# A feed-forward part with its two first norms in one operation and the second norm's inverse deviation applied to the output

## The diff under test

The layer norm of an already normalised row is put together with the norm before it: one subtraction and one product with (v (1 + e) + e^2)^-0.5 give `hn` from `y_in`, and `z`, its statistics and its place in the pipeline go. The inverse deviation of the norm over 1024 is no longer applied in `gn`, which now only subtracts the mean; with the weights' scale folded in (`inv_sq`), it multiplies the down projection's result in `out_sb`, in place of the scale alone. The leads and lags are shorter, the order of each engine's work in a round is another (the gelu comes first on ScalarE, the statistics first on VectorE, the bias matmuls and the up projection first on TensorE), the first calls stand at other slots, and `hn` has four buffers. The diff, with the old bodies of the `feed` functions left out:

```diff
-Y_LEAD, Z_LEAD, HN_LEAD, H_LEAD, PARTS_LEAD, YB_LEAD = 5, 4, 3, 2, 1, 3
-STATS_LAG, NORM_LAG, TURN_LAG, DOWN_LAG, OUT_LAG = 1, 2, 3, 4, 5
+Y_LEAD, HN_LEAD, YB_LEAD, H_LEAD = 4, 3, 3, 2
+TURN_LAG, DOWN_LAG, OUT_LAG = 2, 3, 3
-FEED_AT = {(STEPS - 1, 11): -5, (STEPS - 1, 13): -4, (STEPS, 1): -3, (STEPS, 5): -2, (STEPS, 6): -1, (STEPS, 7): 0,
-           (STEPS, 8): 1, (STEPS, 12): 2, (STEPS + 1, 0): 3}
-FEED_LATER = range(4, TILES_ALL + OUT_LAG)
+FEED_AT = {(STEPS - 1, 8): -4, (STEPS - 1, 12): -3, (STEPS, 5): -2, (STEPS, 6): -1, (STEPS, 9): 0,
+           (STEPS, 10): 1, (STEPS + 1, 0): 2}
+
+FEED_BESIDE_AT = {**{at: f for at, f in FEED_AT.items() if f != 1}, (STEPS, 13): 1}
+FEED_LATER = range(3, TILES_ALL + OUT_LAG)
...
-    return -Y_LEAD <= f < TILES_ALL + STATS_LAG
+    return -Y_LEAD <= f < TILES_ALL
...
+                dve.tensor_tensor(weights.inv_sq[:], w_scale[:, 1:2], w_scale[:, 1:2], ALU.mult)
...
-        half4, g1_sb, n1_sb = sb("half4", [P, QT]), sb("g1_sb", [P, DC]), sb("n1_sb", [P, DC])
-        g_stats, y_stats, z_stats = sb("g_stats", [P, 2, 2, 6]), sb("y_stats", [P, 2, 6]), sb("z_stats", [P, 2, 6])
-        mv, var, rstd, gbias = sb("f_mv", [P, 2, 3, 2]), sb("f_var", [P, 2, 3]), sb("f_rstd", [P, 2, 3]), sb("gbias", [P, 2])
+        half2, g1_sb, n1_sb = sb("half2", [P, 2]), sb("g1_sb", [P, DC]), sb("n1_sb", [P, DC])
+        g_stats, y_stats = sb("g_stats", [P, 2, 2, 6]), sb("y_stats", [P, 2, 6])
+        mv, var, rstd, neg_mean = sb("f_mv", [P, 2, 2, 2]), sb("f_var", [P, 2, 2]), sb("f_rstd", [P, 4, 2]), sb("neg_mean", [P, 2])
...
-        z, hn, ht_hi, ht_lo = sbf("z", [P, 2, D]), sbf("hn", [P, 2, D]), sbf("ht_hi", [P, 2, DC, P], F32R), sbf("ht_lo", [P, 2, DC, P], F32R)
+        hn, ht_hi, ht_lo = sbf("hn", [P, 4, D]), sbf("ht_hi", [P, 2, DC, P], F32R), sbf("ht_lo", [P, 2, DC, P], F32R)
...
-                    sp.wait_ge(z_ready, QT * (b - 1))
+                    sp.wait_ge(hn_ready, QT * (b - 1))
...
             def feed(f):
...
+                if f == -Y_LEAD:
+                    pool.wait_ge(half2_set, 1)
+                    for kind, m in TILES_IN:
+                        pool.wait_ge(tile_split[kind, m], B)
+                    pool.tensor_scalar(b1_parts[:], mask_raw[:], 0.0, 0.0, ALU.mult, ALU.mult).then_inc(b1_zeroed, 1)
+                if tile_ok(f, 0):
+                    if f == 0:
                         pool.wait_ge(vec_in, 48)
+                    pool.wait_ge(gn_ready, f + 1)
+                    wait_for(pool, g_turned, f - 1)
+                    pool.tensor_tensor(gm[:, f % 2], gn[:, f % 2], g2_row[:], ALU.mult).then_inc(gm_ready, 1)
+                if tile_ok(f, -H_LEAD):
+                    x = f + H_LEAD
                     pool.wait_ge(h_hi, x + 1)
                     pool.tensor_tensor(ht_lo[:, x % 2], ht[:, x % 2], ht_hi[:, x % 2].bitcast(F32),
                                        ALU.subtract).then_inc(h_lo, 1)
+                if stats_ok(f):
+                    pool.wait_ge(vared, stats_done(f))
+                    pool.tensor_tensor(rstd[:, f % 4], var[:, f % 2], half2[:], ALU.pow).then_inc(rstded, 1)
...
+                if tile_ok(f, 0):
+                    if f == 0:
+                        pe.wait_ge(exped, STEPS * SLOTS)
+                        pe.wait_ge(b1_in, 16)
+                    wait_for(pe, gelued, f - 1)
+                    for h in range(HALVES):
+                        pe.matmul(f_ps[:, f % 2, h * 512:(h + 1) * 512], weights.two_ones[:],
+                                  b1_parts[:, h * 512:(h + 1) * 512], start=True, stop=False)
+                    pe.wait_ge(h_lo, f + 1)
+                    for c in range(DC):
+                        for part_of_h in (ht_hi, ht_lo):
+                            for h in range(HALVES):
+                                last = pe.matmul(f_ps[:, f % 2, h * 512:(h + 1) * 512], part_of_h[:, f % 2, c],
+                                                 t1[:, c, h * 512:(h + 1) * 512], start=False,
+                                                 stop=c == DC - 1 and part_of_h is ht_lo)
+                    last.then_inc(up, 1)
                 if tile_ok(f, TURN_LAG):
...
-                        last = pe.transpose(h_ps[:, c * P:(c + 1) * P], hn[:, x % 2, c * P:(c + 1) * P], ident[:])
+                        last = pe.transpose(h_ps[:, c * P:(c + 1) * P], hn[:, x % 4, c * P:(c + 1) * P], ident[:])
...
                         take_chunk(at, dt, gt, jt)
-                    if (step(at), s) in FEED_AT:
-                        feed(FEED_AT[step(at), s])
+                    if (step(at), s) in FEED_BESIDE_AT:
+                        feed(FEED_BESIDE_AT[step(at), s])
             def feed(f):
+                if tile_ok(f, 0):
+                    if f == 0:
+                        units_are_over(act, "kv")
+                    wait_for(act, gn_ready, f - 1)
+                    act.wait_ge(up, f + 1)
+                    act.activation(act_out[:, f % 2], f_ps[:, f % 2], ACT.Gelu,
+                                   scale=weights.scale[:, 0:1]).then_inc(gelued, 1)
                 if tile_ok(f, -H_LEAD):
...
+                if tile_ok(f, TURN_LAG):
+                    x = f - TURN_LAG
+                    act.wait_ge(g_turned, x + 1)
+                    wait_for(act, down, x - 1)
+                    act.activation(gt_hi[:, x % 2], g_ps, ACT.Copy).then_inc(g_hi, 1)
+                if tile_ok(f, 0):
+                    act.wait_ge(negated, f + 1)
+                    wait_for(act, gm_ready, f - 1)
+                    act.activation(gn[:, f % 2], act_out[:, f % 2], ACT.Identity, bias=neg_mean[:, f % 2:f % 2 + 1],
+                                   scale=1.0).then_inc(gn_ready, 1)
             run_loop(act, body)
             for f in FEED_LATER:
...
-                    if (step(at), s) in FEED_AT:
-                        feed(FEED_AT[step(at), s])
+                    if (step(at), s) in FEED_BESIDE_AT:
+                        feed(FEED_BESIDE_AT[step(at), s])
             def feed(f):
                 q = f % 2
                 if f == -Y_LEAD:
                     dve.memset(mv[:], 1.0).then_inc(mv_set, 1)
                     dve.wait_ge(mv_set, 1)
                 if stats_ok(f):
                     if tile_ok(f, -Y_LEAD):
                         x = f + Y_LEAD
                         v = x // QT % 2
                         dve.wait_ge(y_in_s[v], 16 * (x // TILES + 1))
                         last = dve.bn_stats(y_stats[:, q], y_in[:, v, x % QT])
+                    if tile_ok(f, 0):
+                        dve.wait_ge(gelued, f + 1)
                         for h in range(2):
+                            last = dve.bn_stats(g_stats[:, q, h], act_out[:, f % 2, h * 512:(h + 1) * 512])
                     last.then_inc(stat, 1)
                     dve.wait_ge(stat, stats_done(f))
+                    if tile_ok(f, 0):
                         last = dve.bn_aggr(mv[:, q, 0], g_stats[:, q])
                     if tile_ok(f, -Y_LEAD):
                         last = dve.bn_aggr(mv[:, q, 1], y_stats[:, q])
                     last.then_inc(aggr, 1)
                     dve.wait_ge(aggr, stats_done(f))
+                    wait_for(dve, rstded, stats_done(f - 2))
+                    if tile_ok(f, 0):
+                        wait_for(dve, gn_ready, f - 1)
+                        dve.tensor_scalar(neg_mean[:, q:q + 1], mv[:, q, 0, 0:1], -1.0, None, ALU.mult).then_inc(negated, 1)
+                    dve.tensor_scalar(var[:, q, 0:1], mv[:, q, 0, 1:2], EPS, weights.inv_sq[:, 0:1], ALU.add, ALU.mult)
+                    dve.tensor_scalar(var[:, q, 1:2], mv[:, q, 1, 1:2], 1.0 + EPS, EPS * EPS, ALU.mult,
+                                      ALU.add).then_inc(vared, 1)
                 if tile_ok(f, TURN_LAG):
                     x = f - TURN_LAG
                     dve.wait_ge(g_hi, x + 1)
                     dve.tensor_tensor(gt_lo[:, x % 2], g_ps, gt_hi[:, x % 2].bitcast(F32),
                                       ALU.subtract).then_inc(g_lo, 1)
+                if tile_ok(f, -H_LEAD):
+                    x = f + H_LEAD
+                    dve.wait_ge(h_taken, x + 1)
+                    wait_for(dve, up, x - 1)
+                    dve.tensor_copy(ht_hi[:, x % 2], ht[:, x % 2]).then_inc(h_hi, 1)
+                if tile_ok(f, -HN_LEAD):
+                    x = f + HN_LEAD
+                    if x == 0:
+                        units_are_over(dve, "q")
+                    dve.wait_ge(rstded, stats_done(f - 1))
+                    wait_for(dve, h_turned, x - 3)
+                    dve.tensor_scalar(hn[:, x % 4], y_in[:, x // QT % 2, x % QT], mv[:, (f - 1) % 2, 1, 0:1],
+                                      rstd[:, (f - 1) % 4, 1:2], ALU.subtract, ALU.mult).then_inc(hn_ready, 1)
+                if tile_ok(f, OUT_LAG):
+                    x = f - OUT_LAG
+                    v, t = x // QT % 2, x % QT
+                    dve.wait_ge(down, x + 1)
```

(66 more changed lines are left out.)

## What the kernel has to compute

```python
x = x + xattn(layernorm(x), ctx_1024, ...)
x = x + ffn(layernorm(x), ...)

def ffn(x):                                   # x is already normalised once
    h = layer_norm(x, ln1_g, ln1_b)           # over 256
    h = einsum('bsd,hd->bsh', h, ternary_quant(w1)) + b1
    h = gelu(h, approximate=False)
    h = layer_norm(h, ln2_g, ln2_b)           # over 1024
    return einsum('bsh,dh->bsd', h, ternary_quant(w2)) + b2
```

## Baseline

| what | before |
|---|---|
| device time, median of three (lowest to highest) | 1962.98 us (1957.06 to 1965.42) |
| profiled execution's own time | 1961.16 us |
| its span | 1959.4 us |
| granted TensorE clock, mean (1840 to 1920 us) | 0.987 (1.00) |
| busy in the span: TensorE, VectorE, ScalarE, GpSimd | 96%, 73%, 72%, 78% |
| busy in 1840 to 1860 us, of 20 us: the same four | 20.00, 19.73, 14.10, 17.53 |
| `gm` on GpSimd, two starts in a row | 1849.84, 1855.29 us |
| `g_stats` on VectorE, two starts in a row near the end | 1930.79, 1936.01 us |

### One profiled run, no edit

The page is one execution under the profiler, slowest core; times in us unless marked ns, Lnnn a source line. Parts: engine busy times, 40 slices in busy tenths (PEclk is TensorE's granted clock), DMA queues, the critical chain, the costliest instruction groups (busy, mean ns, idle before and its releaser), DMA issues.

```text
span 1959.4 us, 58847 instructions
## 1 busy us (share of the span) xinstructions
PE 1880.4 (96%) x23772; PEld 1422.9 (73%) x23772; DVE 1436.9 (73%) x2946; ACT 1412.8 (72%) x2495; POOL 1524.1 (78%) x1403
## 2 busy tenths in 40 slices
PE   2899999999999999999999999999999999977998
PEld 2777777777777777777777777777777777746887
DVE  4567777777777767777777777777668767777997
ACT  2677877787777777777777777777778777745775
POOL 1677888778877887788778877787789887656886
PEclk8899999999999999999999999999999999998999
DMA  5532434233333434332433332343434332201111
GB/s 159 129 71 67 118 85 105 70 95 88 98 85 98 107 80 112 86 95 74 107 85 100 86 102 68 91 107 89 102 98 107 80 94 69 72 7 38 52 43 33
DMA packets 151592, 168.85 MB, mean 86 GB/s; under 512 B 77814, under 2 KB 100598, under 8 KB 151068
## 3 DMA queue, kind: packets, MB, share of 16 engines
q1 hardware_dynamic: 151276, 164.97, 33.0%
q0 software_dynamic: 48, 0.13, 0.1%
HBM read 63.33 MB, written 17.83 MB: 41 GB/s over the span
## 4 chain that ended last, share of the span: by engine, by line
PE 85%; DVE 10%; issue 1%; POOL 1%; DMA 1%; ACT 1%; POOLq 0%; SPq 0%; DVEq 0%
PE m_ps L786 28%; PE m_ps L856 23%; PE s_ps L840 18%; PE t_ps L824 14%; DVE g_stats L1232 2%; DVE gt_lo L1247 1%; PE s_ps L841 1%; DVE z L1184 1%; DVE out_sb L1201 1%; DVE f_var L1243 1%; PE m_ps L915 1%; DVE s_ps L1145 1%; DVE y_stats L1225 0%; DVE hn L1184 0%; DVE gbias L1252 0%
## 5 line engine op out<-in xcount | busy, mean ns | idle before, releaser
L747 POOL TENSOR_SCALAR probs<-probs,rinv 128x1024 f32<-128x1024 f32 x512 | 597.5, 1167 | 303.5 <-DVE rinv L1152 299.0
L1145 DVE CUSTOM_DVE_ANT_0 s_ps<-s_ps,mask_bias 128x1024 f32<-128x1024 f32 x512 | 630.4, 1231 | 147.6 <-PE s_ps L841 133.9
L1046 ACT ACTIVATE probs<-s_ps,low 128x1024 f32<-128x1024 f32 x512 | 568.9, 1111 | 1.0 <-DVE low L1145 1.0
L856 PE MATMUL m_ps<-pt,v_sb 128*64 128x512 f32 x2048 | 471.1, 602 | 0.0
L840 PE MATMUL s_ps<-k_hi,q_both 64*128 64x512 f32 x1024 | 443.2, 433 | 4.6 <-POOL k_lo L752 2.8
L841 PE MATMUL s_ps<-k_hi,q_both 64*128 64x512 f32 x1024 | 443.3, 433 | 0.0
L1114 DVE COPY pt<-t_ps 128x512 f32<-128x512 f32 x512 | 350.2, 684 | 104.1 <-PE t_ps L824 98.0
L824 PEld LDWEIGHTS t_ps<-ident,probs 64*128 64x128 f32 x8192 | 311.4, 138 | 114.7 <-issue 109.3
L824 PE MATMUL t_ps<-ident,probs 64*128 64x64 f32 x8192 | 344.1, 223 | 8.8 <-DVE pt L1114 5.5
L1017 ACT ACTIVATE pt<-t_ps 128x512 f32<-128x512 f32 x512 | 305.9, 598 | 59.1 <-PE m_ps L856 43.6
L856 PEld LDWEIGHTS m_ps<-pt,v_sb 128*64 128x64 f32 x2048 | 136.7, 137 | 261.9 <-issue 261.5
(11 more groups left out here) (141 smaller groups left out, 3911.9 us busy)
## 6 DMA issues: line engine op xcount, KB each, us to landing
q_both<-q_both SPq DMA_DIRECT2D x128, 256.0 KB, 3.7
wq_both<-wq_both SPq DMA_DIRECT2D x64, 256.0 KB, 4.8
wk_both<-wk_both SPq DMA_DIRECT2D x128, 128.0 KB, 3.1
wv_both<-wv_both SPq DMA_DIRECT2D x64, 256.0 KB, 4.2
raw_w<-in_wq SPq DMA_DIRECT2D x32, 256.0 KB, 4.9
raw_w<-in_wk SPq DMA_DIRECT2D x32, 256.0 KB, 4.4
raw_in<-in_ctxT SPq DMA_DIRECT2D x32, 256.0 KB, 4.5
raw_w<-in_wv SPq DMA_DIRECT2D x32, 256.0 KB, 3.5
```

The costliest lines, as they stand in the source:

```text
L747: pool.tensor_scalar(tile, tile, rinv[:, t:t + 1], 1.0, ALU.mult, ALU.mult).then_inc(normed, 1)
L856: last = pe.matmul(out, now[:, g, 2 * j + r], chunk, start=j == 0, stop=j == QT - 1)
L1046: act.activation(probs[:, t % (2 * QT)], s_ps[:, t % 2], ACT.Exp, bias=low[:, t:t + 1], scale=-1.0, accum_out=rowsum[:, t:t + 1]).then_inc ...
L1145: dve.tensor_tensor_reduce(out=tile, in0=tile, in1=bias, scale=1.0, scalar=LARGEST, op0=ALU.add, op1=ALU.min, accum_out=low[:, s:s + 1]).t ...
```

## Forecast, written ahead of the run

It took GpSimd's 4.7 us a round, excluded by VectorE's ht_hi and hn, to bound rounds at 5.4 us. Gains of 5, 6 and 1 to 2 us, less 2 to 3, made about 10: 1953 us, between 1936 and 1985.

## Measured

New time over old: 1.0037, so close to no change.

The changed kernel takes 1967.82 us (median of 15 runs, 1966.47 to 1970.74), the kernel before 1960.56 us (15 runs): 1.0037 times the time, 95% interval 1.0028 to 1.0045. It is slower by about 7 us.

The account below looks back on a forecast made before the run.

Parts of the forecast that it names:

- a round of 5.4 us: Feed-forward rounds, one 128-row tile each: GpSimd's 4.7 us stay, ht_hi and hn exclude its work; rounds gain 1 to 2 us.
- about 8 us gained where the rounds begin and end: Ends of the feed-forward part: 5 us from the third batch's wait, 6 from the emptying, less 2 to 3 for later entry.
- way to the other side: Feed-forward rounds: ht_hi and hn wait out gm's 2.40 us, round about 6.9 us, 2000 us in all; slower had chance 0.27.
- floor of 5.22 us: Last feed-forward rounds before the change, relieved of work, come 5.22 us apart; taken for TensorE's floor, its work not reduced.
- The wait of 5.20 us for the third batch's rows: VectorE's wait in the feed-forward part: falls away because the rows are asked for a round later, counted as 5 us.
- the first round would be entered later: Start of the feed-forward rounds: a later entry into the first round, a loss of 2 to 3 us.
- The emptying: End of the feed-forward part: three lags in place of five, last gn not waiting for power and gbias; 6 us gained.

## Review

### Why the prediction was wrong

The forecast was 1953 us, faster, from a round of 5.4 us in place of 5.45 and about 8 us gained where the rounds begin and end. Measured were 1967.82 us against 1960.56, slower by 0.37%. The time lies inside the stated range, and in the band within 0.5% of the kernel before, which had a chance of 0.27; the direction was wrong. That it stayed so near is luck: the rounds cost some 24 us where 1 to 2 were to be gained, and the ends gave more than was forecast.

**The main cause.** In each round of the changed kernel VectorE's normalisation `hn`, an operation of 0.40 us, starts 0.16 us after GpSimd's product `gm` has started and waits it out: 2.48 us. VectorE takes its work in order, so the output, the next statistics, the negated mean, ScalarE's `gn` and the next `gm` all come behind that wait, and the round is 6.30 us in place of 5.45: 23.8 us over 28 rounds. The stretch of these rounds grew by 18 us (177.2 to 177.4 against 159.1 to 159.2 us), because the first of them were longer before the change (see the ends, below). With the copy `ht_hi` and `hn` moved ahead of `gt_lo`, so that both are done before `gm` starts, `hn` took 0.40 us, a round 5.32 us and the kernel 1946.78 us: 21.0 us less than the change as it was made, and 0.76% faster than the kernel before.

**The step that failed: a round of 5.4 us.** The prediction saw that `hn` and `ht_hi` exclude GpSimd's work, from an operation that took 1.92 us beside a `gm` where it usually takes 0.2. It then gave the round what GpSimd's 4.7 us and the two operations' own 0.28 and 0.40 us come to (it does not write this sum out), as if each found a gap and VectorE never waited. Before the change they had one: `gm` waited for the variance, the power, `gbias` and `gn`, and VectorE did `z`, `hn` and `ht_hi` in the last part of that wait. The change takes three links out, so `gm` starts 1.42 us after `neg_mean` starts (1853.72 less 1852.30). In that time VectorE has the two variances, `gt_lo` of 1.22 us and `ht_hi`, and reaches `hn` 1.58 us after it (1853.88). The race is lost by 0.16 us, and `hn` loses 2.1 us, because the wait lasts to the end of the instruction.

The profile of the kernel before had one such case, near the start of its rounds, in a round of 7.45 us: `z`, 0.5 us in the later rounds, took 2.62 us and ended 0.15 us behind `gm` (the first line is from the chain of waits, the second from GpSimd's timeline):

```profile
1792.26 2.62 DVE z L1184
...
1792.33 2.40 POOL L678 TENSOR_TENSOR gm<-gn,g_row 128x1024 f32<-128x1024 f32 x1 [1.16 <-ACT gn L1064]
```

**The prediction's way to the other side was the right mechanism, sized too large.** It had a round of `gm`, `hn`, output, statistics and `gn` in a row, 6.9 us, 2000 us in all, for the case that both `ht_hi` and `hn` come behind `gm`'s start. The round was that circle, at 6.30 us: `ht_hi` still gets in ahead (1847.39 against 1847.42), so only `hn` waits, and it ends 0.14 us behind `gm`, so its own 0.40 us hardly add to the round.

**Rivals.** `hn` is not slow by itself: moved, it took 0.40 us with the same operands. With `hn` moved alone, the wait went over to `ht_hi` (0.28 to 2.25 us) and the kernel stayed at 1968.49 us. With `gm` in two instructions, `hn` took 1.39 us and the kernel 1949.40 us. TensorE's order is not the cause either: it is the changed one in the kernel of 1946.78 us, and with the former one the kernel took 2123.93 us.

**The rule behind the wait.** The Trainium skill states it in "SBUF — State Buffer", section "Who interferes with whom": copies, casts and `tensor_scalar` in two-port modes contend with GpSimd, the one that issues first has the shared ports for the whole instruction, and the other fully blocks. The runs agree: `hn`, begun 0.16 us behind `gm`, ended with the GpSimd instruction that was under way, after 2.48 us with one `gm` and 1.39 with two halves. No run shows which mode it ran in. The same section of the Trainium skill also says that an operation of VectorE with at most one input in SBUF, outside those modes, does not contend; `gt_lo` beside `gm` took its 1.21 us.

**VectorE's share is not its work.** Before and after it shows 19.7 to 19.8 us busy of 20, which reads like an engine at its limit. With `ht_hi` and `hn` moved ahead of `gt_lo` it shows 16.85, with the changed kernel's operations and more rounds in the same time. The difference to the changed kernel is waiting that the records book as busy. What sets the round then is TensorE, at 5.32 us: from 1840 to 1862 us the chain of waits holds its instructions alone. The prediction's floor of 5.22 us was no floor of TensorE's: in those last rounds before the change the chain runs over VectorE, with `f_var`, usually 0.2 us, taking 1.72 and 1.92 us beside `gm`.

**The ends.** The wait of 5.20 us for the third batch's rows is gone, as forecast. It held up the round after the gelu of tile 3, which took 10.36 us before, so its gain lies within the 28 rounds: they lost 18.3 us and not 23.8, which is 5.5 us back. The way from the attention's last exponential to the gelu of tile 3, where 2 to 3 us were to be lost because the first round would be entered later, is 3 to 5 us shorter in two pairs of profiles (42.38 and 41.88 against 45.56 and 46.59). The emptying was forecast 6 us shorter and is about 3 us shorter (17.89 and 17.82 against 20.65 and 21.42). Together 11 to 14 us came back, where about 8 were forecast.

**What stays open.** From the attention's last exponential to the end the changed kernel takes 12.4 and 9.7 us more in the two pairs of profiles, but the medians differ by 7.3. The attention ended anywhere from 1729.43 to 1734.18 us in two profiles of the same changed kernel and at 1736.82 in the one with `ht_hi` and `hn` moved, so a few microseconds of difference lie ahead of the feed-forward part; why they favour the changed kernel in the median wasn't found.

### What to carry to other kernels

When a change lets an operation of GpSimd start earlier, look at what VectorE does at that moment: here a copy or a `tensor_scalar` between SBUF tensors that came a little later waited out the whole instruction, and with it everything behind it on VectorE, which takes its work in order. Look for an operation whose duration has grown to that of another engine's, not for idle time, since the wait is booked as busy. The remedies are order (put the short operations ahead of the other engine's start) or a shorter instruction on the other engine; against the changed kernel they were worth 21.0 and 18.4 us.

### What the runs showed of the hardware

Between two GpSimd instructions in a row the waiting VectorE operation gets in: with `gm` in two halves `hn` ended after 1.39 us, 1.13 us ahead of the end of the second half, and the pair took 2.69 us where one instruction took 2.39 alone; how much of the 0.30 us is `hn`'s doing is not shown. A start 0.16 us behind `gm` cost `hn` 2.1 us and the round 1.0 us (6.30 against 5.32). The same exclusion acts the other way only slightly here: `gm` took 2.50 us when `ht_hi` had started 0.03 us ahead of it, against 2.39 us undisturbed. Starts this close do not tell who goes first: the `z` that took 2.62 us started 0.07 us ahead of `gm` by the records. An operation of three columns waits as well: before the change `f_var` ended 0.02 to 0.04 us behind `gm` in every round in which it met one, whether it took 0.2 or 1.9 us.
